# Four transformer layers on one core: the last layer's routing steps placed by a table per engine, six experts' weights loaded a stage earlier

## What was changed

The one table becomes six: for TensorE, ScalarE and VectorE one for the first three batches and one for the last, each with the unit and the place in it (for TensorE behind the gate, the up or the down product). On VectorE the routing of the next batch is regrouped. GpSimd scatters 12 choices ahead of a batch's first reciprocal root and 8 ahead of the second, by choice rather than by tile, and waits for the copied rows behind the first four. Six experts' weights are loaded at the start of this stage, into the space of weights no longer needed. The experts' own stage keeps two more slots for weights, takes its nine slots for choices from both spaces, and sums into x where it stood in a buffer of four tiles.

```diff
-        SOFT_1, SOFT_2, BEST, WEIGHTS, SPLIT = 2, 3, 4, 8, 11
+        SOFT_1, SOFT_2, BEST, WEIGHTS, SPLIT = 2, 3, (4, 6), (7, 8, 12), 14
...
-        LOOSE = {"back": 1, "turn": 3, "hidden": 4, "output": 6, "last": 9, "logits": 10, "best": 11, "picked": 13, "ranks": 15,
-                 "slots": 16}
-        TIGHT = {"back": 1, "turn": 2, "hidden": 3, "output": 4, "last": 5, "logits": 6, "best": 7, "picked": 8, "ranks": 9,
-                 "slots": 10}
+        PE_AT = {"back": (1, "gate"), "turn": (3, "down"), "hidden": (4, "up"), "output": (5, "up"), "last": (8, "up"),
+                 "logits": (9, "gate"), "ranks": (13, "gate")}
+        PE_AT_END = {"back": (1, "gate"), "turn": (3, "up"), "hidden": (3, "down"), "output": (4, "up"), "last": (6, "up"),
+                     "logits": (6, "down"), "ranks": (9, "gate")}
+        ACT_AT = {"back": (2, "after"), "turn": (3, "after"), "hidden": (4, "after"), "output": (7, "after"), "last": (8, "after"),
+                  "copy 0": (9, "after"), "logits": (10, "after"), "copy 1": (10, "after"), "copy 2": (11, "after"),
+                  "copy 3": (12, "after"), "weights": (13, "after")}
+        ACT_AT_END = {"back": (2, "after"), "turn": (3, "after"), "hidden": (4, "first"), "output": (6, "after"), "last": (6, "after"),
+                      "logits": (7, "first"), "copy 0": (8, "after"), "copy 1": (8, "after"), "copy 2": (9, "after"),
+                      "copy 3": (9, "after"), "weights": (9, "after")}
+        DVE_AT = {"back": (1, "after"), "output": (5, "after"), "logits": (9, "after"), "best": (10, "after"), "picked": (11, "after"),
+                  "slots": (13, "after")}
+        DVE_AT_END = {"back": (1, "first"), "output": (4, "first"), "logits": (7, "first"), "best": (8, "first"),
+                      "picked": (8, "first"), "slots": (9, "first")}
...
+        block.sync(g.load_experts)
...
                 if lo == 0:
                     pool.wait_ge(l_xn_made, (a + 1) * TPB)
                     pool.wait_ge(slots_made, (a + 1) * 3)
-                    pool.wait_ge(copied, (a + 1) * 2 * TPB)
...
                 for n in range(lo, hi):
-                    j, k = divmod(n, K3)
+                    k, j = divmod(n, TPB)
+                    if n == TPB:
+                        pool.wait_ge(copied, (a + 1) * 2 * TPB)
...
-            EARLY = 10
+            FIRST, SECOND = 12, 20
             for a in range(BATCH):
+                if a == 1:
+                    pool.wait_ge(g.zeroed, g.zero_count)
+                if a:
+                    scatter(a - 1, 0, FIRST)
                 rstd(a, 2 * a + 1)
-                if a == 0:
-                    pool.wait_ge(g.zeroed, g.zero_count)
-                if a >= 1:
-                    scatter(a - 1, 0, EARLY)
+                if a:
+                    scatter(a - 1, FIRST, SECOND)
                 rstd(a, 2 * a + 2)
-                if a >= 1:
-                    scatter(a - 1, EARLY, TPB * K3)
+                if a:
+                    scatter(a - 1, SECOND, TPB * K3)
             scatter(BATCH - 1, 0, TPB * K3)
...
-                after(sp, t_made, e - RING + 1)
-                sp.dma_start(w[:, e % RING, :, :], weights[e, :, :, :]).then_inc(w_loaded[e % RING], 16)
+                if e >= EARLY:
+                    after(sp, t_made, e - RING + 1)
+                    sp.dma_start(w(e), weights[e, :, :, :]).then_inc(w_loaded[e % RING], 16)
...
-                    after(act, out_stored[t % 4], t // 4 * 16)
-                    nc.scalar.copy(done[:, t % 4, :], ps_1[n % 2][:, 0, 0:D]).then_inc(sum_kept, 1)
+                    nc.scalar.copy(g.x[:, t, :], ps_1[n % 2][:, 0, 0:D]).then_inc(sum_kept, 1)
...
+    def load_experts(sp):
+        for e in range(EARLY):
+            sp.dma_start(g.w_early[:, e, :, :], arrays["l3_experts"][e, :, :, :]).then_inc(g.w_early_loaded[e], 16)
```

More of the change, by code:

```diff
@@ L41 @@
 HALF = CAP // 2
+EARLY = 6
 LN_EPS = 1e-5
@@ L826, in chain_at, with due @@
             return a, k - (a + 1) * N
-        LOOSE = {"back": 1, "turn": 3, "hidden": 4, "output": 6, "last": 9, "logits": 10, "best": 11, "picked": 13, "ranks": 15,
-                 "slots": 16}
-        TIGHT = {"back": 1, "turn": 2, "hidden": 3, "output": 4, "last": 5, "logits": 6, "best": 7, "picked": 8, "ranks": 9,
-                 "slots": 10}
-        def at(k):
+        PE_AT = {"back": (1, "gate"), "turn": (3, "down"), "hidden": (4, "up"), "output": (5, "up"), "last": (8, "up"),
[12 more added lines that the diff above has]
+                      "picked": (8, "first"), "slots": (9, "first")}
+        def due(k, place, table, table_at_end):
             a, i = chain_at(k)
-            steps = LOOSE if a < BATCH - 1 else TIGHT
-            return a, [n for n, v in steps.items() if v == i and a >= 0]
+            steps = table if a < BATCH - 1 else table_at_end
+            return a, [n for n, v in steps.items() if v == (i, place) and a >= 0]
+        block.sync(g.load_experts)
         @block.tensor
@@ L913, in ranks, with chain_step @@
                 last.then_inc(ranked, 1)
+            def chain_step(k, place):
+                a, now = due(k, place, PE_AT, PE_AT_END)
+                if "back" in now:
+                    turn_back(a, turn)
+                if "turn" in now:
+                    context_turn(a)
+                if "hidden" in now:
+                    context_hidden(a)
+                if "output" in now:
+                    context_output(a)
+                if "last" in now:
+                    last_turn(a)
+                if "logits" in now:
+                    last_logits(a)
+                if "ranks" in now:
+                    ranks(a)
             turn_next(0)
@@ L929, in _ @@
                     nc.tensor.matmul(ps_g[s][:, :], wg[:, u, :], xs, start=True, stop=True).then_inc(gate_made, 1)
+                    chain_step(k, "gate")
                     after(pe, part_made, k - 1)
@@ L943, in _ @@
                             turn_weights(b + 1)
[L944 to L958, removed]
+                    chain_step(k, "up")
                     if b > BATCH and i == 1:
@@ L968, in _ @@
                                      stop=i == n - 1).then_inc(summed, 1)
+                if k < UNITS:
+                    chain_step(k, "down")
             pe.wait_ge(x_added, 2 * BATCH - 1)
@@ L1031, in copy_weights, with chain_step @@
                     nc.scalar.copy(rows[:, a % 2, j, 1:, D + 1:], rows[:, a % 2, j, 0:1, D + 1:].to_broadcast([P, K3 - 1, E3])).then_inc(copied, 1)
+            def chain_step(k, place):
+                a, now = due(k, place, ACT_AT, ACT_AT_END)
+                if "back" in now:
+                    act.wait_ge(x_added, a + 1)
+                    normalised(a, cx_xn[:, :, :], cx_xn_made, 2 * a + 1)
+                if "turn" in now:
+                    context_keep(a)
+                if "hidden" in now:
+                    context_gelu(a)
+                if "output" in now:
+                    act.wait_ge(cx_added, a + 1)
+                    last_normalised(a)
+                if "last" in now:
+                    last_keep(a)
+                if "logits" in now:
+                    last_exponentials(a)
+                for j in range(TPB):
+                    if f"copy {j}" in now:
+                        copy_x(a, j)
+                if "weights" in now:
+                    copy_weights(a)
             keep_next(0)
@@ L1035, in _ @@
             keep_weights(0)
-            for k in range(UNITS + 1):
-                a, now = at(k)
+            for k in range(UNITS):
                 if k < UNITS:
+                    chain_step(k, "first")
                     b, i, n, u = unit(k)
@@ L1042, in _ @@
                     nc.scalar.activation(act_out[:, k % 2, :], ps_g[k % 2][:, :], ACT.Silu).then_inc(silu_made, 1)
-                    if i == 0 and b >= 1:
+                    if i == 0 and 1 <= b <= BATCH:
                         keep_delta(b - 1)
@@ L1051, in _ @@
                             keep_weights(b + 1)
[L1052 to L1073, removed]
+                    chain_step(k, "after")
+                    if i == 0 and b > BATCH:
+                        keep_delta(b - 1)
             keep_delta(2 * BATCH - 1)
@@ L1151, in route @@
                     route_softmax(b, i - SOFT_1)
[L1152 to L1155, removed]
+                elif i in BEST:
+                    route_best(b, 2 * BEST.index(i))
+                    route_best(b, 2 * BEST.index(i) + 1)
+                elif i in WEIGHTS:
+                    route_weights(b, WEIGHTS.index(i))
                 elif i == SPLIT:
@@ L1235, in last_slots, with chain_step @@
                 assert l_done[0] == (a + 1) * L_CHAIN
[L1237 to L1255, removed]
+            def chain_step(k, place):
+                a, now = due(k, place, DVE_AT, DVE_AT_END)
                 if "back" in now:
@@ L1267, in _ @@
                     last_slots(a)
+            normalise(0)
```

(61 more changed lines are left out.)

## The program it belongs to

```python
x = x + jnp.tanh(g_ffn[2]) * _L2_ffn_ref(_layernorm(x, axis=-1), ...)      # 32 experts, top 6, one shared
x = x + jnp.tanh(g_xattn[3]) * _L3_xattn_ref(_layernorm(x, axis=-1), ctx_1024, ctx_1024)  # gelu between two products
x = x + jnp.tanh(g_ffn[3]) * _L3_ffn_ref(_layernorm(x, axis=-1), ...)

def _L3_ffn_ref(hidden_states, wg, shared_w1, shared_w2, expert_w1, expert_w2):   # 64 experts, top 8, capacity 160
    shared_out = _swiglu(x, shared_w1, shared_w2)
    w_topk, idx_topk = jax.lax.top_k(jax.nn.softmax(x @ wg.T, axis=-1), TOPK)     # weights divided by their sum
    ...                                       # rank of a choice within its expert, in token order
    valid = rank < CAPACITY
    buf = zeros((64, 160, 128)).at[se, rank].set(x[st], mode='drop')
    h = jnp.einsum('ech,efh->ecf', buf, expert_w1)
    x1, x2 = jnp.split(h, 2, axis=-1)
    out = jnp.einsum('ecf,ehf->ech', x1 * jax.nn.silu(x2), expert_w2)
    combined = zeros((2048, 128)).at[st].add(where(valid, out[se, rank] * sw, 0))
    return shared_out + combined
```

## Baseline

| what | us |
|---|---|
| median of three runs | 1464.63 |
| the profiled execution | 1463.84 |
| its span | 1461.5 |
| PE, DVE, ACT, POOL busy | 1259.4, 886.1, 705.5, 640.9 |
| PE, DVE, ACT, POOL busy between 1100 and 1120 | 17.63, 8.96, 6.72, 11.00 |
| PE, DVE, ACT, POOL busy between 1200 and 1300 | 55.47, 20.73, 24.05, 50.42 |
| last SiLU unit's sum copied, first row of experts asked for | 1195.3, 1240.31 |
| loads of the eight choices asked for, from | 1428.31 |

### Its profile

How to read it: one execution, slowest core, us unless ns; L and a number is a source line. 1 busy time by engine, 2 the same in 40 slices (tenths; PEclk the granted TensorE clock), 3 DMA queues, 4 the chain that set the end, 5 groups by cost and what they waited for, 6 DMA issues and landing times. The chain is left out here.

```text
span 1461.5 us, 22785 instructions
## 1 busy us (share of the span) xinstructions
PE 1259.4 (86%) x7390; PEld 872.9 (60%) x7390; DVE 886.1 (61%) x1986; ACT 705.5 (48%) x1910; POOL 640.9 (44%) x704
## 2 busy tenths in 40 slices
PE   2998899999999999969967995998889760999994
PEld 2787457547646646758834883443434320999994
DVE  5675676786786776757754774657664530344444
ACT  1554457547647646737623772245444430344430
POOL 5454571782583596432231120000556576355550
PEclk9999899999999999979978996999999985899997
DMA  6940000000000000000000000000111010878856
GB/s 227 410 168 1 0 1 2 1 1 2 1 1 1 2 0 4 8 1 2 1 7 3 2 1 1 1 1 1 48 50 56 33 30 7 321 274 284 299 214 263
DMA packets 53939, 99.65 MB, mean 68 GB/s; under 512 B 20078, under 2 KB 36178, under 8 KB 53184
## 3 DMA queue, kind: packets, MB, share of 16 engines
q1 hardware_dynamic: 42816, 84.00, 15.7%
q0 software_dynamic: 8704, 13.17, 2.7%
q10 hardware_dynamic: 2304, 1.05, 0.2%
HBM read 67.06 MB, written 35.23 MB: 70 GB/s over the span
## 5 line engine op out<-in xcount | busy, mean ns | idle before, releaser
L1733 PE MATMUL moh_banks<-sb_moh_wp,moh_x_t 128*128 128x512 f32 x480 | 220.6, 602 | 4.2 <-ACT wide_space L1815 3.7
L1988 DVE TENSOR_TENSOR wide_space<-moh_banks,moh_gated 128x1024 f32<-128x1024 f32 x96 | 116.9, 1218 | 57.1 <-PE moh_banks L1733 45.1
L1733 PEld LDWEIGHTS moh_banks<-sb_moh_wp,moh_x_t 128*128 128x128 f32 x480 | 86.9, 191 | 97.0 <-issue 82.8
L1300 POOL DMA_INDIRECT buffers<-mx_rows,mx_slot_u x128 | 125.3, 979 | 40.4 <-issue 40.4
L1493 DVE TENSOR_TENSOR ex_hid<-ex_ps,ex_sil 128x480 f32<-128x480 f32 x64 | 42.1, 658 | 136.5 <-PE ex_ps L1412 113.6
L1412 PE MATMUL ex_ps<-ex_x_t,ex_w 128*128 128x160 f32 x768 | 117.0, 303 | 0.5 <-DMA ex_w<-in_l_experts 0.5
L1815 ACT ACTIVATE wide_space<-moh_banks,moh_gated 128x64 f32<-128x64 f32 x384 | 83.6, 328 | 67.2 <-PE moh_banks L1733 41.6
L1978 DVE TENSOR_REDUCE moh_ntop<-moh_banks 128x1 f32<-128x512 f32 x120 | 77.1, 683 | 64.2 <-PE moh_banks L1671 63.8
L2040 POOL TENSOR_TENSOR moh_half<-moh_spread 128x640 f32<-128x640 f32 x32 | 50.3, 1582 | 134.2 <-DVE moh_spread L1970 134.2
L1412 PEld LDWEIGHTS ex_ps<-ex_x_t,ex_w 128*128 128x128 f32 x768 | 108.2, 193 | 1.0 <-DMA ex_w<-in_l_experts 0.9
L1824 ACT ACTIVATE moh_probs<-moh_banks,moh_ntop 128x512 f32<-128x512 f32 x120 | 81.6, 686 | 47.8 <-DVE moh_ntop L1978 47.8
(11 more groups left out here) (384 smaller groups left out, 2922.8 us busy)
## 6 DMA issues: line engine op xcount, KB each, us to landing
ex_w<-in_l_experts SPq DMA_DIRECT2D x64, 576.0 KB, 6.8
chosen<-zero_rows SPq DMA_DIRECT2D x16, 512.0 KB, 15.4
ex_w<-chosen SPq DMA_DIRECT2D x16, 512.0 KB, 9.0
buffers<-no_tokens SPq DMA_DIRECT2D x10, 772.0 KB, 23.9
ex_rows<-buffers SPq DMA_DIRECT2D x16, 482.5 KB, 4.0
sb_moh_wp<-in_moh_wp SPq DMA_DIRECT2D x1, 3840.0 KB, 18.0
buffers<-mx_rows,mx_slot_u POOLq DMA_INDIRECT x128, 2.4
chosen<-ex_out,ex_rows POOLq DMA_INDIRECT x80, 3.5
```

The lines of the kernel that those rows point to most:

```text
L1300: nc.gpsimd.indirect_dma_start(g.buffers[:, :], bass.IndirectOffsetOnAxis(ap=slot_u[:, s, j, k:k + 1], axis=0), rows[:, s, j, k, :], None, ...
L1733: nc.tensor.matmul(banks[:, e, :], x_t[:, b % 2, j, :], w["moh_wp"][:, kind * ME + e, :], start=True, stop=True).then_inc(projected, 1)
L1988: nc.vector.tensor_tensor(prod[:, s, e:e + width, :].rearrange("p e (h d) -> p e h d", h=MH), banks[:, e:e + width, :].rearrange("p e (h d ...
```

## Expected

GpSimd's scatters of batches 2 and 3 were taken to bound the kernel; 26 us from their earlier start, less 6 for batch 3's late chain, plus 2, took 22 off 1464.6: 1443 us, between 1430 and 1456.

## On the chip

Run time went down by 1.6%.

The changed kernel took 1442.12 us, the median of four runs (1441.3 to 1443.64), beside 1464.7 us (1464.45 to 1466.9) before, where a fourth run has been added: a ratio of 0.9843 (95% interval 0.9831 to 0.9854), 22.6 us less.

A forecast was written before the change was run, and what follows sets the result against it.

The forecast's parts named there:

- GpSimd bounds, and the start of batch 2's scatters sets the end: Ahead of the experts: 64 scatters of batches 2 and 3 run almost unbroken, 1151.0 to 1235.2 us; their start moves the end.
- Six us from scatters ahead of the root, eight from slots three units earlier: Batch 2's scatter start: twelve choices ahead of the normalisation gain nearly 6 us, slots in unit 13 instead of 16 gain 8.
- Twelve us from ScalarE's later steps: ScalarE in three batches: normalising steps a unit later no longer hold up the SiLU, about 4 us per batch, 12 us.
- Six us off because batch 3's chain comes late: Batch 3's chain: late for its own scatters, as gelu, exponential and two normalisations stay in line; 6 us taken off.
- Two us from early weights and the sum in place: Experts' stage: loading six experts early and summing into x in place give about 2 us more, by estimate.
- The way to slower: Twelve scatters (15 us) ahead of each root: with late slots ScalarE and SiLU wait, 8 us per batch; 1481 us, slower 0.06.

## Afterwards

### Why the prediction was right, and which of its steps were not

The prediction was 1443 us and the kernel took 1442.12. The resource that sets the end, the size of the gain and its split along the time axis were right; what each edit was held to give was not. That the sum came within 1 us is in part luck: undone by edit, the distance of ScalarE's steps was worth 17.7 us where 12 were forecast, while the order on GpSimd was worth 4.1 and the earlier slots by themselves nothing, where 14 less 6 were; the misses largely cancel.

**GpSimd bounds, and the start of batch 2's scatters sets the end: right.** The prediction took 64 scatters, almost without a break, as the last thing ahead of the experts. From the first of them to the experts' first load the kernel before took 89.3 us, and four kernels with the reciprocal roots ahead of the scatters took 88.4 to 88.5, whatever their units did.

**Six us from scatters ahead of the root, eight from slots three units earlier: the sum right, the parts not separate.** The forecast was for scatters ahead of the reciprocal root of the next batch, and for slots made three units earlier. The scatters began 6.8 us behind the fourth batch's sum before and 7.2 us ahead of it after: 14.0 us, as forecast. By position 9.2 of them are the cast of the slots, from 1.0 us behind the sum to 8.2 ahead of it, and 4.8 the scatters' start behind that cast, 5.8 us before and 1.0 after. With the roots put first again the slots were still early, but the scatters began 5.7 us behind the sum and the time was 1446.5 us; with the slots and the other later steps put back in their old units too, 6.0 us behind it and 1445.8. Early slots alone buy nothing; what they add once the scatters go first is not shown, as scatters first with the old units were not run. And the earlier start is largely paid for: the root now stands behind twelve scatters, which costs 2.8 us in the batches and 5.9 us from the first scatter to the experts, so the order on GpSimd was worth 4.1 of the 12.9 us.

**Twelve us from ScalarE's later steps: the main cause, under-sized.** The three batches became 11.35 us shorter. The forecast was that ScalarE, meeting its normalisations one unit later, would no longer stand there with the next SiLU behind it. That mechanism is the main cause of the measured gain. What counts is the distance between VectorE's statistics and ScalarE's normalisation, with the root on GpSimd between: none before, one unit for the first normalisation and two for the second after. With the roots first and no distance, the kernel took 1464.1 us; with the roots first and the distances, 1446.5. That is 17.7 us for two entries of one table, and in the trace the three batches went from 187.3 to 169.6 us while ScalarE's six waits for the shift that GpSimd makes from the root fell from 29.6 to 3.2. A second unit at the second normalisation showed no gain: with the later steps in their old units only one was left to the second normalisation, it waited 1.7 to 1.8 us each time, and the three batches took 167.1 us, less than the 169.6. Everything else in the tables for the first three batches that was undone gave nothing: TensorE's places between products 0.3 us, the regrouped routing 0.3, and the new unit numbers of the later steps cost about 2. In the kernel before, the SiLU of the next unit stood behind a normalisation that waited 3.9 to 5.6 us, in each of the three batches and at both normalisations. The Trainium skill, page "PSUM — Partial Sum Buffer", section "Engine vs sequencer instructions", says that the queues of ScalarE, VectorE and GpSimd are strict first-in-first-out; the trace agrees, as that SiLU started only when the normalisation had.

**Six us off because batch 3's chain comes late: the size right, the cause wrong.** From the first scatter of batch 2 to the experts 5.1 us were lost, 4.0 of them between the scatters of batch 2 and those of batch 3. The prediction named the gelu, the exponential and the normalisations in line. With nine scatters ahead of the root in place of twelve, and that work unchanged, the stretch from the first scatter to the experts went from 94.4 to 90.1 us and the time to 1435.1. So 4.3 of the 5.1 us came from the root behind twelve scatters.

**Two us from early weights and the sum in place: 2.3, from the latter.** The forecast worked this term out from no row. With the four-tile buffer back, the part from the first load of choices to the end took 33.1 us again (33.2 before), where it had become 31.0. The early weights show no gain: from the experts' first load to that point the kernel before took 188.0 us, and ten kernels with early weights 187.3 to 188.5. The first expert's product came 4.95 us behind the stage's first load, 5.12 before, and 3.7 of it was the rows' arrival in both.

**The way to slower** (slots come late, and ScalarE waits behind the twelve scatters with the SiLU behind it) did occur in part, though the slots were early, with 4.4 and 4.8 us on the first normalisation of two batches, but not in the second, which has two units of distance. With distances cut by one unit it grew to 6.0 and 7.6 us, and there the order on GpSimd gained nothing: 1453.9 us with it, 1453.4 without.

What is open: the table for the last batch was not undone by itself. Between the fourth sum and the experts, with the roots first in both, the changed tables take 94.1 us and the kernel before 96.0; these 2 us were not tested apart. Nor were the scatters by choice rather than by tile, and the later wait for the copied rows.

### What to carry to other kernels

Where a step passes from one in-order engine to a second and on to a third, put the third engine's part at least one unit of the loop behind the first's: here that distance alone was worth 17.7 us, a second unit showed no gain of its own, and moving steps earlier or between products gave nothing. When a long run of issues and a short step that others wait for share an engine, count how long the run ahead of the short step may be: twelve scatters were too many and nine were not, 7 us apart. Undo the parts together as well as one by one; here scatters ahead of the root were worth 4.1 us with the distances kept and nothing with them cut by a unit.

### What the runs showed of the hardware

A scatter of 128 rows takes GpSimd 0.97 us in the trace and 1.28 us from one to the next, but it is not done then: the last one of the changed kernel starts at 1214.47, its row ends at 1215.4, and its data have landed 2.2 us after its start. The Trainium skill, page "Perfetto Trace Analysis", section "DMA Instruction — SWDGE (GPSIMD)", says that the profile's end of such an instruction is the end of writing descriptors and not of moving data, and the trace agrees. The experts' first load goes out at 1220.54, 5.1 us behind the row's end, and most of that is the change of stage: GpSimd's queue passes the wait for the scatters at 1216.7, spends 2.67 us in a drain from 1216.9, and the rest goes to clearing semaphores and the barriers of all engines. The kernel before has the same drain of 2.67 us.

A wait of TensorE can cost more than itself. In the kernel with the roots first and no distance, TensorE stood idle from 1113.0 to 1115.35 us for VectorE; between 1115 and 1117 its granted clock was 0.51, the 1.2 GHz level, and a pair of products that had taken 1.02 us took 1.91. Over the three batches TensorE was busy 164.7 us at a mean clock of 0.98 there, and 160.8 at 1.00 with the distances, so up to 3.9 of the 17.7 us are products slowed in this way.

A switch between SiLU and gelu on ScalarE costs one table load of 1.28 us and nothing more that the trace shows. ScalarE's timeline of the changed kernel around the gelu:

```profile
1147.20 0.59 ACT L1011 COPY mx_delta<-mx_sum_t 128x512 f32<-128x512 f32 x1 [1.12 <-PE mx_sum_t L984]
1147.81 1.28 ACT L1032 ACT_TABLE_LOAD   x1
1149.10 0.59 ACT L1032 ACTIVATE mx_cx_hid<-mx_turn 77x512 f32<-77x512 f32 x1
1149.71 1.28 ACT L1083 ACT_TABLE_LOAD   x1
```

The Trainium skill, page "ScalarE: Activation LUTs", section "What ACT_TABLE_LOAD costs", gives 1.28 us for the load and 1.38 us more for a drain. The load agrees; the drain does not show here, since the copy ends at 1147.79, the load starts at 1147.81, and the gelu starts 0.01 us behind the load.
